# Tokens and taps broadcast to all partitions by their transfers, one-hot rows made by GpSimd, taps quantised in rows

**Trace summary.** One profiled execution on the slowest core, in us unless ns is written; L12 is line 12 of the kernel. 1 busy time (PEld: TensorE's weight loads), 2 busy tenths in 40 slices (PEclk: granted clock), 3 DMA queues, 4 the chain that ended last, 5 costly groups with the idle time before them and its releaser, 6 DMA issues.

```text
span 85.9 us, 1768 instructions; the slowest of 8 cores (83.9 to 85.9 us)
## 1 busy us (share of the span) xinstructions
PE 74.2 (86%) x503; PEld 47.4 (55%) x503; DVE 70.0 (82%) x322; ACT 58.1 (68%) x138; POOL 45.8 (53%) x107
## 2 busy tenths in 40 slices
PE   4969999997979999999899999998997997898100
PEld 3535898773546976696455978983542441341000
DVE  4368889798976559399998999999999999999580
ACT  2429167479999989899789896019599977639000
POOL 5088008341501811529406143862979989999970
PEclk9999999999999999999999999999999999999975
DMA  0316920000000000000000000000001200006011
GB/s 20 47 9 133 286 70 8 4 0 0 0 0 0 0 8 0 4 4 0 0 0 0 11 0 0 0 0 0 0 0 50 80 0 4 0 0 231 13 61 61
DMA packets 3469, 2.37 MB, mean 28 GB/s; under 512 B 482, under 2 KB 3072, under 8 KB 3460
## 3 DMA queue, kind: packets, MB, share of 16 engines
q1 hardware_dynamic: 3450, 2.25, 9.2%
q10 hardware_dynamic: 10, 0.01, 0.1%
HBM read 1.21 MB, written 1.05 MB: 26 GB/s over the span
## 4 chain that ended last, share of the span: by engine, by line
PE 52%; DVE 20%; POOL 9%; ACT 7%; DMA 3%; issue 3%; POOLq 1%; ACTq 1%; DVEq 0%
PE ps_o L543 13%; PE ps_y L610 10%; DVE acc L1249 7%; PE ps_s L526 6%; DMA y<-in_x_dram 3%; POOL half_sums L1625 3%; ACT y_odd L843 3%; POOL out_sb L1641 2%; PE ps_s L610 2%; PE ps_y L376 2%; ACT th L807 2%; PE ps_o L489 2%; PE ps_o L468 2%; PE ps_a L489 2%; PE ps_a L504 2%
## 5 line engine op out<-in xcount | busy, mean ns | idle before, releaser
L843 ACT ACTIVATE y_odd<-ps_y,combine_y 128x128 f32<-128x128 f32 x40 | 11.5, 377 | 6.2 <-PE ps_y L610 5.4
L543 PEld LDWEIGHTS ps_o<-u,probs 128*128 128x128 f32 x128 | 15.1, 192 | 1.1 <-ACT probs L816 0.6
L543 PE MATMUL ps_o<-u,probs 128*128 128x129 f32 x128 | 15.4, 276 | 0.0
L1249 DVE SCALAR_TENSOR_TENSOR acc<-ps_y,combine_y,acc 128x128 f32<-128x128 f32 x40 | 13.8, 345 | 0.4
L1625 POOL TENSOR_TENSOR half_sums<-y_odd 128x512 f32<-128x512 f32 (+1 forms) x9 | 10.4, 1153 | 2.1 <-ACT y_odd L843 2.0
L807 ACT ACTIVATE th<-ps_s,unscale 128x512 f32<-128x512 f32 x16 | 10.3, 687 | 0.1
L610 PE MATMUL ps_y<-expert_hi,h2T_hi 128*128 128x512 f16 x20 | 7.6, 382 | 1.3 <-ACT y_odd L843 0.9
L1249 DVE SCALAR_TENSOR_TENSOR acc<-ps_s,combine_y,acc 128x128 f32<-128x128 f32 x24 | 8.3, 345 | 0.4 <-PE ps_s L610 0.2
L816 ACT ACTIVATE probs<-th 128x1024 f32<-128x1024 f32 x8 | 8.3, 1054 | 0.1
L610 PE MATMUL ps_y<-expert_lo,h2T_hi 128*128 128x512 f16 x20 | 7.6, 379 | 0.0
L610 PE MATMUL ps_y<-expert_hi,h2T_lo 128*128 128x512 f16 x20 | 7.6, 379 | 0.0
(11 more groups left out here) (257 smaller groups left out, 184.4 us busy)
## 6 DMA issues: line engine op xcount, KB each, us to landing
out_dram<-out_sb SPq DMA_DIRECT2D x3, 256.0 KB, 2.1
expert_w<-in_L_ffn_expert_w_dram SPq DMA_DIRECT2D x1, 512.0 KB, 5.7
beta_w<-in_L_ffn_beta_w_dram SPq DMA_DIRECT2D x1, 512.0 KB, 6.8
out_dram<-out_sb SPq DMA_DIRECT2D x2, 128.0 KB, 1.7
attn_w<-n_attention_weights_dram SPq DMA_DIRECT2D x1, 64.0 KB, 2.9
emb<-in_L_tok_emb_weight_dram SPq DMA_DIRECT2D x1, 56.0 KB
conv<-n_L_tok_conv_weight_dram ACTq DMA_DIRECT2D x1, 1.0 KB
emb<-in_L_tok_emb_weight_dram SPq DMA_DIRECT2D x1, 6.5 KB
```

The costliest lines, as they stand in the source:

```text
L543: last = nc.tensor.matmul(o, probs[b % 2][:, t, s * P:(s + 1) * P], u1[b][:, t, 0:D + 1], start=(t == 0), stop=(t == J - 1))
L843: last = nc.scalar.activation(y_odd[i // 2 % 4][:, i % 2, n, :], y, ACT.Copy, scale=combine_y[b][:, j, HE + n:HE + n + 1])
L1249: nc.vector.scalar_tensor_tensor(acc[b][:, j, :], y_slot(b, j)[0][0][:, e * D:(e + 1) * D], combine_y[b][:, j, e:e + 1], acc[b][:, j, :], ...
```

**Old kernel.**

| | before |
|---|---|
| time, median of 3 runs (lowest to highest) | 86.44 us (86.02 to 87.64) |
| profiled execution: its span on the slowest core | 85.9 us |
| spans of the 8 cores | 83.9 to 85.9 us |
| TensorE busy | 74.2 us, 86% |
| VectorE busy | 70.0 us, 82% |
| ScalarE busy | 58.1 us, 68% |
| GpSimd busy | 45.8 us, 53% |
| chain that ended last, by engine | PE 52%, DVE 20%, POOL 9%, ACT 7%, DMA 3% |

**Reference program.**

```python
h = tok(x, emb_weight, conv_weight)            # 32 x 512 tokens, 125 words, D = 128
h = h + attn(layernorm(h), attention_weights)
h = h + ffn(layernorm(h), Ins_tk, gate_w, expert_w, expert_b, gamma_w, beta_w, rmod_w)

def fake_quant(w):                             # one scale for the whole tensor
    scale = max(abs(w)) / 127
    return round(w / scale) * scale

def tok(y, emb_weight, conv_weight):
    e = fake_quant(emb_weight)[clip(y, 0)] * (y >= 0)
    # depthwise convolution over the token before and the token itself: two taps for each of the D channels
    return relu(conv(pad_left(e, 1), fake_quant(conv_weight)))

def attn(u, w):
    return softmax(tanh((u @ w) @ u.T)) @ u

def ffn(x, ...):                               # 8 experts, the top 2 of each token, modulated
    combine = top2(softmax(x @ gate_w + router_gamma))
    return einsum('ne,end->nd', combine, gam * (einsum('nl,eld->end', x, expert_w) + expert_b) + bet)
```

**Modification.** The tokens are loaded broadcast over 128 partitions, in two transfers (sequence 0, 256 KB; sequences 1 to 3, 768 KB), and so are the taps (128 KB); before, these were 8 KB and 1 KB. GpSimd makes all four one-hot rows straight from the loaded tokens, and its constants are split into pieces that come between and behind the one-hot rows. VectorE quantises the taps as rows of 256 elements on every partition, in steps placed between those of the embedding's scale. The transfer of the experts' weights moves ahead of that of the attention weights. The rest of the diff renames semaphores, gives the embedding other PSUM banks and waits on the new pieces of the constants.

```diff
-        conv = sb("conv", [1, D * 2], fp32)
-        one = sb("one", [1, 1], fp32)
-        taps_round = sb("taps_round", [P, 2], fp32)
-        taps_coarse = sb("taps_coarse", [P, 2], fp32)
-        taps_hi = sb("taps_hi", [P, 2], fp16)
-        taps_lo = sb("taps_lo", [P, 2], fp16)
+        conv = sb("conv", [P, D, 2], fp32)
+        taps_round = sb("taps_round", [P, D, 2], fp32)
+        taps_coarse = sb("taps_coarse", [P, D, 2], fp32)
+        taps_hi = sb("taps_hi", [P, D, 2], fp32)
+        taps_lo = sb("taps_lo", [P, D, 2], fp32)
...
-        y = sb("y", [B, S], i32)
-        y_row = sb("y_row", [P, S], fp16)
-        off = sets("off", [P, S], fp16, 2)
+        y = sb("y", [P, B, S], i32)
...
+            sp.dma_start(expert_w[:, :, :], expert_weight.rearrange("e l d -> l e d")).then_inc(loaded["expert"], 16)
             sp.dma_start(attn_w[:, :], attn_weight).then_inc(loaded["attn"], 16)
             sp.dma_start(gate_w[:, :], gate_weight).then_inc(loaded["gate"], 16)
...
-            def spread_rows(b):
...
-            def turn_conv():
...
-            def spread_conv_max():
+            def spread_emb_max():
...
-            def spread_taps():
...
             def spread_attn_max():
-
-                pe.wait_ge(taps_split, 1)
                 pe.wait_ge(attn_max_found, 1)
-                nc.tensor.transpose(ps_s[0][:, 0:P], weight_max[:, 0:1].to_broadcast([P, P]), ident[:, :])\
-                  .then_inc(attn_max_mm, 1)
+                nc.tensor.transpose(ps_o[0][:, ATTN_AT:ATTN_AT + P], weight_max[:, 0:1].to_broadcast([P, P]),
+                                    ident[:, :]).then_inc(attn_max_mm, 1)
...
-            keep_warm(ps_b, 7)
-            turn_conv()
-            keep_warm(ps_b, 3)
-            spread_conv_max()
-            keep_warm(ps_b, 1)
-            spread_rows(0)
-            spread_rows(1)
-            keep_warm(ps_b, 1)
+            keep_warm(ps_a, 10)
             spread_emb_max()
-            keep_warm(ps_b, 2)
-            spread_taps()
-            keep_warm(ps_b, 2)
+            keep_warm(ps_a, 9)
             spread_attn_max()
-            spread_rows(2)
             embed(0)
-            spread_rows(3)
             embed(1)
-            keep_warm(ps_b, 2)
+            keep_warm(ps_y[1], 2)
             embed(2)
...
-            act.dma_start(conv[:, :], conv_weight.rearrange("d o k -> o (d k)")).then_inc(loaded["conv"], 16)
-            act.dma_start(y[:, :], tokens).then_inc(y_loaded, 16)
+            act.dma_start(conv[:, :, :], conv_weight.rearrange("d o k -> o d k").to_broadcast([P, D, 2]))\
+               .then_inc(loaded["conv"], 16)
+            act.dma_start(y[:, 0:1, :], tokens[0:1, :].unsqueeze(0).to_broadcast([P, 1, S])).then_inc(first_y_loaded, 16)
+            act.dma_start(y[:, 1:B, :], tokens[1:B, :].unsqueeze(0).to_broadcast([P, B - 1, S]))\
+               .then_inc(other_y_loaded, 16)
...
-            def one_hot_on_scalar(b):
...
+            def quantize_conv(n):
+
+                if n == 1:
+                    dve.wait_ge(loaded["conv"], 16)
+                    ins = nc.vector.tensor_reduce(quant_top[:, 1:2], conv[:, :, :], AX.XY, ALU.max,
+                                                  apply_absolute_value=True)
+                elif n == 2:
+                    dve.wait_ge(conv_step, 1)
+                    ins = nc.vector.tensor_scalar(quant_step[:, 1:2], quant_top[:, 1:2], 1.0 / QMAX, None, ALU.mult)
+                elif n == 3:
+                    dve.wait_ge(conv_step, 2)
+                    ins = nc.vector.reciprocal(quant_inv[:, 1:2], quant_step[:, 1:2])
+                elif n == 4:
+                    dve.wait_ge(conv_step, 3)
+                    ins = nc.vector.tensor_scalar(taps_coarse[:, :, :], conv[:, :, :], quant_inv[:, 1:2],
+                                                  COARSE * ROUND, ALU.mult, ALU.add)
+                elif n == 5:
+                    dve.wait_ge(conv_step, 3)
+                    ins = nc.vector.tensor_scalar(taps_round[:, :, :], conv[:, :, :], quant_inv[:, 1:2], ROUND,
+                                                  ALU.mult, ALU.add)
+                elif n == 6:
+                    dve.wait_ge(conv_step, 4)
+                    ins = nc.vector.tensor_scalar(taps_hi[:, :, :], taps_coarse[:, :, :], COARSE * ROUND, None,
+                                                  ALU.subtract)
+                else:
+                    dve.wait_ge(conv_step, 6)
+                    ins = nc.vector.scalar_tensor_tensor(taps_lo[:, :, :], taps_round[:, :, :], ROUND,
+                                                         taps_hi[:, :, :], ALU.subtract, ALU.subtract)
+                ins.then_inc(conv_step, 1)
+
+            def quantize_emb(n):
+
+                if n == 1:
+                    dve.wait_ge(emb_max_mm, 1)
+                    ins = nc.vector.tensor_reduce(quant_top[:, 0:1], ps_o[1][:, 0:V], AX.X, ALU.max)
+                elif n == 2:
+                    dve.wait_ge(emb_step, 1)
+                    ins = nc.vector.tensor_scalar(quant_step[:, 0:1], quant_top[:, 0:1], 1.0 / QMAX, None, ALU.mult)
+                elif n == 3:
+                    dve.wait_ge(emb_step, 2)
+                    ins = nc.vector.reciprocal(quant_inv[:, 0:1], quant_step[:, 0:1])
+                else:
+                    dve.wait_ge(emb_step, 3)
+                    ins = nc.vector.tensor_scalar(emb_q[0:V, :], emb[0:V, :], quant_inv[0:V, 0:1], ROUND,
+                                                  ALU.mult, ALU.add)
+                ins.then_inc(emb_step, 1)
+
             def measure_emb():
                 dve.wait_ge(loaded["emb"], 32)
                 nc.vector.tensor_reduce(emb_max[0:V, :], emb[0:V, :], AX.X, ALU.max, apply_absolute_value=True)\
                   .then_inc(emb_max_found, 1)
 
-            def measure_conv():
...
-            def quant_conv():
...
-            def quant_emb():
...
-            def split_taps():
...
-            def quantize_emb():
...
+            def make_table(part):
+                dve.wait_ge(emb_step, 4)
+                dve.wait_ge(conv_step, 6 + part)
+                rows = emb_q[0:V, :].unsqueeze(1).to_broadcast([V, 2, D])
+                taps = (taps_hi, taps_lo)[part][0:V, :, :].rearrange("p d k -> p k d")
+                nc.vector.scalar_tensor_tensor((table_hi, table_lo)[part][0:V, :, :], rows, ROUND, taps,
+                                               ALU.subtract, ALU.mult).then_inc(table_ready, 1)
 
             def make_h_scale():
+                dve.wait_ge(emb_step, 2)
+                dve.wait_ge(conv_step, 2)
                 nc.vector.tensor_tensor(h_scale[:, :], quant_step[:, 0:1], quant_step[:, 1:2], ALU.mult)\
                   .then_inc(h_scaled, 1)
-
-            def make_table():
...
 
...
-            def one_hot(b):
...
-            measure_conv()
-            quant_conv()
+            quantize_conv(1)
             measure_emb()
-            split_taps()
-            quant_emb()
+            quantize_conv(2)
+            quantize_conv(3)
+            quantize_conv(4)
+            quantize_conv(5)
+            quantize_emb(1)
+            quantize_conv(6)
+            quantize_emb(2)
+            quantize_conv(7)
+            quantize_emb(3)
+            quantize_emb(4)
+            make_table(0)
+            make_table(1)
             measure_attn()
-            quantize_emb()
-            make_table()
             make_h_scale()
             scale_attn()
-            one_hot(2)
             stats_1(0)
-            one_hot(3)
             aggregate_1(0)
...
+            def one_hot(b):
+                pool.wait_ge(tokens_made, 1)
+                if b == 0:
+                    pool.wait_ge(first_y_loaded, 16)
+                else:
+                    pool.wait_ge(other_y_loaded, 16)
+                nc.gpsimd.tensor_scalar(onehot[b][0:V, 1:S + 1], y[0:V, b, :], float(V - 1), vocab_id[0:V, 0:1],
+                                        ALU.min, ALU.is_equal).then_inc(onehot_ready[b], 1)
...
-            make_consts()
-
+            make_ident()
+            make_tokens()
+            one_hot(0)
+            one_hot(1)
+            make_norm_consts()
+            make_centre()
+            make_sixteenth()
+            make_ident16()
+            one_hot(2)
+            one_hot(3)
+            make_own_column()
+            make_ones(0)
+            make_ones(1)
+            make_ones(2)
+            make_ones(3)
+            make_lo_rows()
+            make_first_wins()
+            make_in_block()
+            make_packs()
             rstd_1(0)
             mask_means()
             rstd_1(1)
```

More of the change, by code:

```diff
@@ L202, in tower_kernel @@
         O_STEP = 256
[L203 to L206, removed]
+        ps_embed = [ps_a, ps_b, ps_s[0], ps_s[1]]
+        ATTN_AT = 3 * P
         ps_ffn = [ps_b] * (B - 1) + [ps_a]
@@ L217, in tower_kernel @@
```

(93 more changed lines are left out.)

62 lines of the change are left out of this document (18 added, 44 removed).

**Estimate beforehand.** The start-up up to the first scores was taken to bound: rstd(0) 1.0 us later, less 0.8 us slack, makes turn_u1(0) 0.2 us late, and TensorE's 1.2 us gain is lost waiting. Sum +0.2 us: 86.6 us, range 84.6 to 88.8.

**Outcome.** Slower: a run takes 13.6% more time than it did.

| | before | after |
|---|---|---|
| time, median of 4 runs (lowest to highest) | 86.65 us (86.02 to 87.64) | 98.59 us (98.29 to 98.80) |
| ratio, with its 95% interval | | 1.136 (1.127 to 1.145) |
| profiled execution: its span on the slowest core | 85.9 us | 97.1 us |
| TensorE, VectorE, ScalarE, GpSimd busy | 74.2, 70.0, 58.1, 45.8 us | 75.4, 69.1, 55.6, 53.0 us |

The account below looks back on a forecast made before the run.

Parts of the forecast that it names:

- a chain over GpSimd runs beside TensorE's: In the start, GpSimd's rstd(0) and the u tiles finish 0.8 us before TensorE wants them; rstd(0) would start 1.0 us later.
- 8.2 us: Landing time of the last 768 KB of broadcast tokens: about 6 us of transfers for about 1.9 MB, counted from 2.2 us.
- about 6 us: Time to move about 1.9 MB at 214 to 321 GB/s, perhaps somewhat more, before the last tokens land.
- 0.7 us: Time for each of GpSimd's four one-hot rows, 512 elements a row, sized from y_row's 0.60 us.
- forecast at 14.1 us: Start of rstd(0) on GpSimd, after the tokens' landing, the one-hot rows and all constants; 1.0 us later than before.
- TensorE would start embed(0) near 7.4 us and so gain 1.2 us: Tables ready near 6.5 us, embed(0) held by the attention maximum until about 7.4 us; TensorE gains about 1.2 us.
- The named way to the slow side: Over 88.2 us needs one-hots over 1.2 us each or tokens later than 9.5 us; slower by over 2%: chance 0.27.

**Why the prediction was wrong.**

The prediction was 86.6 us (84.6 to 88.8), no measurable difference; the kernel took 98.59 us against 86.65, a ratio of 1.136.

**The main cause is that the broadcast transfers land late.** The changed kernel loads 1.15 MB on top of the rest, and loads it by reading rows of 1, 2 and 6 KB once for each of 128 partitions. With TensorE kept busy by added products in both, the changed kernel took 1.125 of the kernel before, and the same kernel without the broadcasts (constants in place of tokens and taps) 1.021: 10.4 points, some 9 us. GpSimd's one-hot rows are the second part: without broadcasts and with TensorE kept busy the kernel took 1.021 with them on GpSimd and 0.998 with them on VectorE, so 2.3 points, 2 us; beside the broadcasts, moving them to VectorE took the kernel from 1.136 to 1.099, 3.7 points. The third is TensorE's lower rate in the start. In the kernel with neither part (constants for tokens and taps, one-hot rows on VectorE), adding products that only keep TensorE busy took 1.035 to 0.998; in the changed kernel they took 1.136 to 1.125, and there the intervals overlap.

Point by point (rstd(0) is GpSimd's inverse root for the first sequence, u1 the normalised tiles that wait for it, embed(0) the first sequence's embedding products on TensorE):

- *That a chain over GpSimd runs beside TensorE's, with rstd(0) queued behind all one-hot rows and constants.* Right: it is the chain that ended last, and TensorE took the first tiles of u1 9.2 us later (25.15 against 15.94 us).
- *"8.2 us" for the landing of the last 768 KB: this step failed.* They landed at 13.5 us. The sum had the rate of the transfers too high and their amount somewhat too small. The rate of 214 to 321 GB/s was taken from slices in which rows of 512 bytes of distinct weights move, and "about 6 us" for 1.9 MB is its upper end; at 214 GB/s the same sum gives 8.9 us and a landing at 11.1, past the 9.5 us that the prediction itself named as the way to over 88.2 us. Measured, the rate was 37 to 91 GB/s from 2.8 to 6.0 us, while the repeated rows of 1 and 2 KB were read, and 259 GB/s in the mean from 6.4 us up to the landing; and 2.26 MB, not 1.9, had moved by then. An estimate from these: of the 5.3 us, about 2.6 are the slow beginning, 1.4 the larger amount and 1.3 the lower rate behind it (259 GB/s where the sum had taken 317). With the same transfers reading a different row for each partition (one run) the taps landed after 3.1 us instead of 5.5, the first tokens after 3.7 instead of 9.2, and the last 768 KB after 8.9 instead of 11.7 in the median of the eight cores. So the repeated rows are about half of the error, as far as one run shows; that the rest is the amount under way is argued from the rates, not tested by itself.
- *"0.7 us" for a one-hot row on GpSimd: this term was mis-sized.* It takes 2.00 us. The row that it was sized from has 4 partitions (0.60 us for 4 x 512). The row of the same operation over all partitions took 0.54 us for 128 elements a partition, and four times that is 2.16 us:

```profile
5.04 0.54 POOL L1520 TENSOR_SCALAR centre<-ident 128x128 f32<-128x128 f32 x1
```

  The same instruction took 0.49 us on VectorE. The Trainium skill (GPSIMD Engine Reference, section 4.1, Engine selection) calls one-input work on GpSimd roughly line-rate. This trace, with two operations and an int32 source, does not agree: 2.00 us is four times VectorE's 0.49, and the measurement decides.
- These two make up the error of rstd(0): forecast at 14.1 us, it started at 23.5. Of the 9.4 us, 5.3 are the landing (13.5 for 8.2) and 3.9 the three one-hot rows behind it (3 x 1.3).
- *That TensorE would start embed(0) near 7.4 us and so gain 1.2 us.* It started at 15.2 us, as the attention weights, queued behind the experts' 512 KB and beside the broadcasts, landed at 14.5. This was not the cause of the total: with the experts' transfer put back behind them embed(0) started at 12.3 us and the kernel took the same, 1.132. Nor was the gain there without the broadcasts: with constants, one-hot rows on VectorE and TensorE kept busy, embed(0) started at 7.8 to 9.1 us on the eight cores, against 7.5 to 8.6 before. The Trainium skill (DMA: Bandwidth & Descriptors, section Issuing engines are not separate DMA queues) says that transfers of all issuing engines run on the same 16 DMA engines and interleave. The trace agrees: the attention weights' 64 KB, on the other queue than the broadcasts, took 2.9 us to land in the kernel before, 4.4 with only the experts' transfer ahead of them, 8.0 with only the broadcasts beside them, and 12.4 with both.
- *TensorE's rate, for which the prediction had no term.* TensorE stood nearly idle from 9.4 to 14.9 us; embed(0) and embed(1) then took 314 ns a product, against 219 for embed(2). After the gap of 23.7 to 25.1 us the 16 bias products took 3.43 us instead of 1.79, at a granted clock of 0.54, which is near the 1.2 GHz level:

```profile
26.10:29.60 3.50, 3.50 (x18) 3.38 (x17) 3.48 (x16) 2.13 (x5) 1.26 (x3) 0.54 0.00 0
```

  (Stretch, its length, busy us and instructions of PE, PEld, DVE, ACT and POOL, granted clock, DMA share and GB/s, of the changed kernel's slowest core.) Three of the eight cores had bias products of 3.3 to 3.6 us in the timeline, the five others of 2.02, after a like gap. The kernel before already had a hint: its slowest core, the one that the prediction read, took 311 ns a product in embed(0) and started rstd(0) at 13.1 us, the seven others 219 ns and 11.4 to 12.5 us. The Trainium skill (TensorE: Matmul & The Clock Gate, What's actually happening) says that the low rate is the default and that activity releases it. The runs agree: in the kernel with neither part two of eight cores had 219 ns from embed(0) on (spans of 83.7 and 83.9 us, the others 85.2 to 87.5), and with 14 products more ahead of it all eight had.
- *The named way to the slow side, "tokens later than 9.5 us" or "one-hots of over 1.2 us each".* Both came true at once, at 13.5 us and 2.0 us. Each was seen, and neither was given the weight that its thin evidence (one row of another shape, one end of a range of rates) called for.

What stays open: whether the slow repeated reads come from one place of the HBM being read by all DMA engines of one core or of all eight. And two kernels in which the tokens landed earlier (one with the experts' transfer put back behind the small ones, one without the 768 KB transfer) had rstd(0) at 22.0 and 22.2 us instead of 23.5 and the same total. On the slowest core of each, TensorE's products stayed at the longer time beyond 20 us and it took the first tiles of u1 at 24.9 and 25.1 us, as before those edits; that would explain it, but neither was run with TensorE kept busy.

**What to carry to other kernels.**

Before replacing a few products by a broadcast load, count what it moves and from where: 9 KB became 1.15 MB here, read from the same few KB, and cost 9 us to save TensorE four row spreads of 0.64 us each and the spreads of the taps. Where a rate is read as a range, work the sum out at its lower end too. Size an operation on GpSimd from a row with the same operation and as many partitions; when moving it there puts it ahead of a step of the critical chain, everything else in that queue goes ahead of it too. Where a change takes work off TensorE in the start, look at the time of one product before and behind the gap: a lost rate can hide the effect of every other edit, so compare variants with TensorE kept busy too.

**What the runs showed of the hardware.**

- 128 reads of one 2 KB row took 9.2 us to land (256 KB), 128 reads of distinct rows 3.7 us; for rows of 1 KB (128 KB) 5.5 and 3.1 us; for rows of 6 KB (768 KB, behind the others) 11.7 and 8.9 us in the median of eight cores. Leaving out the 768 KB did not change the first (9.0 us).
- A 64 KB transfer on another queue took 8.0 us to land beside the 1.15 MB of broadcasts, against 2.9 us without them.
- A tensor_scalar of two operations, 125 x 512 from int32 to fp16, took 2.00 us on GpSimd and 0.49 us on VectorE.
- Eight cores of one execution of the same program spanned 83.7 to 87.5 us: the two at the short end had products of 219 ns from the first embedding on, the six others 314 ns in the first two. The granted clock that the profile prints was 0.51 in such a stretch of one core and 1.00 in such a stretch of another.
